# Adding the block sums on GpSimd instead of VectorE in a graph network's edge layers

## What was changed

The addition of a finished block's sums to the rows moves from VectorE's queue to GpSimd's, right behind the low part of the same step. block_sum has four places instead of two, so VectorE may reduce four passes ahead. GpSimd's operation has no scalar factor: the product res_w * dot_scale of the layer is multiplied into the second edge weight WE2 and its bias BE2 once, before the edge layers, also on GpSimd. VectorE's multiplication of RW by DS goes.

```diff
--- before.py
+++ after.py
@@ -52,6 +52,7 @@
 PAIRED = STEPS // 2
 RING = 4
 HELD = 4
+TAKEN = 4
 STAGED = 16
 CHUNKED = TILES // STAGED
 DIAGONAL_AT = 16
@@ -178,7 +179,7 @@
         msg_u = carve([P, 2, UNIT, D])
         rest_u = carve([P, 2, UNIT, D])
         parts_u = carve([P, 3, UNIT, 3, D], bf16)
-        block_sum = carve([P, 2, D])
+        block_sum = carve([P, TAKEN, D])
         packed = carve([P, 2, QUAD, P])
         apart = carve([P, BANK], bf16)
         taken[0] = 0
@@ -499,6 +500,11 @@
 
             return [(m, step - (m // 4 * STEPS + NODE_AT[m % 4])) for m in range(4 * LAYERS)]
 
+        taken_at = {}
+        for l in range(LAYERS):
+            for a, (_, t) in enumerate(PASSES):
+                taken_at[l * STEPS + t // UNIT + 3] = l * len(PASSES) + a
+
         def source_at(i, piece, k):
 
             return 9 * i + SPLITS[i].index((piece, k)) + 1
@@ -798,22 +804,30 @@
                 nc.gpsimd.memset(BE2s[:, :, :], 0.0).then_inc(edge_weights_ready, 1)
                 pool.wait_ge(edge_weights_ready, 11)
                 pool.wait_ge(late, 16 * len(narrow_weights))
+                nc.gpsimd.tensor_tensor(RW[:, :], RW[:, :], DS[:, :], ALU.mult).then_inc(edge_weights_ready, 1)
+                pool.wait_ge(edge_weights_ready, 12)
+                both_halves = WE2[:, :, :, :].rearrange("p l a b -> p l (a b)")
+                nc.gpsimd.tensor_tensor(both_halves, both_halves, bc(RW[:, :], 2, 2 * D), ALU.mult)\
+                  .then_inc(edge_weights_ready, 1)
+                nc.gpsimd.tensor_tensor(BE2[:, :, :], BE2[:, :, :], bc(RW[:, :], 2, D), ALU.mult)\
+                  .then_inc(edge_weights_ready, 1)
+                pool.wait_ge(edge_weights_ready, 14)
                 nc.gpsimd.tensor_copy(BE2p[:, 0, :, :], BE2[:, :, :]).then_inc(edge_weights_ready, 1)
-                pool.wait_ge(edge_weights_ready, 12)
+                pool.wait_ge(edge_weights_ready, 15)
                 nc.gpsimd.tensor_tensor(BE2r[:, :, :], BE2[:, :, :], BE2p[:, 0, :, :], ALU.subtract)\
                   .then_inc(edge_weights_ready, 1)
-                pool.wait_ge(edge_weights_ready, 13)
+                pool.wait_ge(edge_weights_ready, 16)
                 nc.gpsimd.tensor_copy(BE2p[:, 1, :, :], BE2r[:, :, :]).then_inc(edge_weights_ready, 1)
-                pool.wait_ge(edge_weights_ready, 14)
+                pool.wait_ge(edge_weights_ready, 17)
                 nc.gpsimd.tensor_tensor(BE2r[:, :, :], BE2r[:, :, :], BE2p[:, 1, :, :], ALU.subtract)\
                   .then_inc(edge_weights_ready, 1)
-                pool.wait_ge(edge_weights_ready, 15)
+                pool.wait_ge(edge_weights_ready, 18)
                 nc.gpsimd.tensor_copy(BE2p[:, 2, :, :], BE2r[:, :, :]).then_inc(edge_weights_ready, 1)
-                pool.wait_ge(edge_weights_ready, 16)
+                pool.wait_ge(edge_weights_ready, 19)
                 for r in range(3):
                     nc.gpsimd.tensor_copy(BE2s[32 * r:32 * r + 1, :, :], BE2p[32 * r:32 * r + 1, r, :, :])\
                       .then_inc(edge_weights_ready, 1)
-                    pool.wait_ge(edge_weights_ready, 17 + r)
+                    pool.wait_ge(edge_weights_ready, 20 + r)
                 pool.wait_ge(rows_in, len(CHUNKS))
                 nc.gpsimd.tensor_copy(X1[:, :, :], normed).then_inc(first_rows_kept, 1)
 
@@ -830,6 +844,23 @@
                     pool.wait_ge(mid_done, u + 1)
                     nc.gpsimd.tensor_tensor(parts_u[:, u % 3, :, 2, :], rest_u[:, u % 2, :, :],
                                             parts_u[:, u % 3, :, 1, :], ALU.subtract).then_inc(low_done, 1)
+
+                def add_sums(at):
+                    l, a = divmod(at, len(PASSES))
+                    c = PASSES[a][0]
+                    pool.wait_ge(block_taken, at + 1)
+                    if a < NB:
+                        for g, (b0, _) in enumerate(NODE_GROUPS):
+                            if l > 0 and b0 == c:
+                                pool.wait_ge(rows_kept, 4 * (l - 1) + g + 1)
+                        if at == 0:
+                            pool.wait_ge(first_rows_kept, 1)
+                        before = X1
+                    else:
+                        pool.wait_ge(block_out, at - NB + 1)
+                        before = H
+                    nc.gpsimd.tensor_tensor(H[:, c, :], block_sum[:, at % TAKEN, :], before[:, c, :], ALU.add)\
+                      .then_inc(block_out, 1)
 
                 def cast_sources(q):
                     pool.wait_ge(slot_rows_in[q % HELD], 16 * (q // HELD + 1))
@@ -864,6 +895,8 @@
                     if 0 <= s < ALL_STEPS:
                         rest(s)
                         low_part(s)
+                    if s in taken_at:
+                        add_sums(taken_at[s])
                     for m, t in groups_at(s):
                         if m == 4 * LAYERS - 1:
                             continue
@@ -1499,7 +1532,7 @@
                         else:
                             pe.wait_ge(attr_back[q % RING], loads_by(q))
                     if n == 0:
-                        pe.wait_ge(edge_weights_ready, 19)
+                        pe.wait_ge(edge_weights_ready, 22)
                     wait(pe, y_done, n - 1)
                     rows_of = slice(D * (u % 2), D * (u % 2 + 1))
                     nc.tensor.matmul(z_ps[:, n % 2, :], W1Z[rows_of, l, u % 2, :, :], attr_u[rows_of, q % RING, :],
@@ -2225,27 +2258,10 @@
                     def take_sums(at):
                         l, a = divmod(at, len(PASSES))
                         v.wait_ge(scatter_done, l * STEPS + PASSES[a][1] // UNIT + 1)
-                        wait(v, block_out, at - 1)
-                        V.tensor_reduce(block_sum[:, at % 2, :],
+                        wait(v, block_out, at - TAKEN + 1)
+                        V.tensor_reduce(block_sum[:, at % TAKEN, :],
                                         sums_ps[:, at % 2, :].rearrange("p (k d) -> p d k", k=3), AX.X, ALU.add)\
                          .then_inc(block_taken, 1)
-
-                    def add_sums(at):
-                        l, a = divmod(at, len(PASSES))
-                        c = PASSES[a][0]
-                        v.wait_ge(block_taken, at + 1)
-                        if a < NB:
-                            if l == 0:
-                                v.wait_ge(first_rows_kept, 1)
-                            for g, (b0, b1) in enumerate(NODE_GROUPS):
-                                if l > 0 and b0 == c:
-                                    v.wait_ge(rows_kept, 4 * (l - 1) + g + 1)
-                            before = X1
-                        else:
-                            v.wait_ge(block_out, at - NB + 1)
-                            before = H
-                        V.scalar_tensor_tensor(H[:, c, :], block_sum[:, at % 2, :], RW[:, l:l + 1], before[:, c, :],
-                                               ALU.mult, ALU.add).then_inc(block_out, 1)
 
                     def total_rows(m):
                         k, b, _ = group_of(m)
@@ -2309,10 +2325,6 @@
                         v.wait_ge(rows_added, 3)
                         V.tensor_tensor(X[:, b, :], X[:, b, :], X1[:, b, :], ALU.add).then_inc(rows_added, 1)
 
-                    taken_at = {}
-                    for l in range(LAYERS):
-                        for a, (_, t) in enumerate(PASSES):
-                            taken_at[l * STEPS + t // UNIT + 3] = l * len(PASSES) + a
                     for s in range(-2, ALL_STEPS + 12):
                         if s in taken_at:
                             take_sums(taken_at[s])
@@ -2326,8 +2338,6 @@
                             product(s)
                         if 0 <= s + 2 < STEPS:
                             hot_second_half(s + 2)
-                        if s in taken_at:
-                            add_sums(taken_at[s])
                         for m, t in groups_at(s):
                             if t == 0:
                                 total_rows(m)
@@ -2449,8 +2459,6 @@
                         rest_of_rows(l, 3)
                         low_rows(l, 2)
                         low_rows(l, 3)
-                        v.wait_ge(late, 16 * len(narrow_weights))
-                        link(V.tensor_tensor(RW[:, :], RW[:, :], DS[:, :], ALU.mult))
                         edge_layers()
                         return
                     else:
```

## What the kernel has to compute

```python
for l in range(5):
    h = leaky(x @ W1[l] + b1[l]) @ W2[l] + b2[l]
    e = leaky(edge_attr @ We1[l] + be1[l]) @ We2[l] + be2[l]
    msg = h[src] * e * dot_scale[l]
    agg = segment_sum(msg, dst, num_segments=3125)
    out = x + agg * res_w[l]
    x = layernorm(out) * ln_g[l] + ln_b[l]
```

## Where the time went without the edit

| | before |
|---|---|
| time, median of 3 | 2296.25 us |
| profiled execution: time, span | 2297.7 us, 2296.0 us |
| TensorE matmul busy | 1968.5 us (86%) |
| TensorE weight load busy | 1638.1 us (71%) |
| VectorE busy | 1826.6 us (80%) |
| ScalarE busy | 1151.6 us (50%) |
| GpSimd busy | 1587.4 us (69%) |
| chain that ended last, largest shares | POOL 33%, PE 28%, ACT 7%, DVE 6% |

### One profiled run, no edit

The page is one execution under the profiler, slowest core; times in us unless marked ns, Lnnn a source line. Parts: engine busy times, 40 slices in busy tenths (PEclk is TensorE's granted clock), DMA queues, the critical chain, the costliest instruction groups (busy, mean ns, idle before and its releaser), DMA issues.

```text
span 2296.0 us, 62528 instructions
## 1 busy us (share of the span) xinstructions
PE 1968.5 (86%) x23587; PEld 1638.1 (71%) x23588; DVE 1826.6 (80%) x3067; ACT 1151.6 (50%) x2012; POOL 1587.4 (69%) x1466
## 2 busy tenths in 40 slices
PE   2467589779777688888879999999999999999996
PEld 0234488779777476766768887888788888888885
DVE  8888797872443699778879888898889978898886
ACT  3577501111110577777755555555555555555553
POOL 1577777237774377777657777777777777777776
PEclk9998799889889899999999999999999999999998
DMA  6221211102121233333333333333333343333332
GB/s 241 29 27 22 27 28 25 16 3 30 22 28 29 71 113 113 114 113 103 104 116 112 125 125 122 116 117 127 118 126 111 119 132 112 125 112 125 125 125 58
DMA packets 229871, 207.11 MB, mean 90 GB/s; under 512 B 135939, under 2 KB 144387, under 8 KB 228587
## 3 DMA queue, kind: packets, MB, share of 16 engines
q1 hardware_dynamic: 216299, 196.33, 28.6%
q0 software_dynamic: 13312, 7.27, 1.4%
HBM read 151.39 MB, written 52.13 MB: 89 GB/s over the span
## 4 chain that ended last, share of the span: by engine, by line
POOL 33%; PE 28%; ACT 7%; DVE 6%; issue 6%; POOLq 1%; DMA 0%; DVEq 0%; SPq 0%; ACTq 0%
POOL adj L826 15%; POOL adj L831 14%; PE agg_ps L1281 9%; ACT adj L1010 7%; PE e_ps L1516 5%; PE agg_ps L1537 4%; PE agg_ps L1559 4%; PE z_ps L1505 4%; POOL adj L839 2%; POOL X L847 1%; PE e_ps L1321 1%; DVE outs L1964 1%; POOLq L519 1%; POOL X L853 1%; PE z_ps L1313 0%
## 5 line engine op out<-in xcount | busy, mean ns | idle before, releaser
L831 POOL TENSOR_TENSOR adj<-adj 128x512 bf16<-128x512 f32 x410 | 504.4, 1230 | 321.0 <-ACT adj L1010 321.0
L756 POOL DMA_INDIRECT slots<-staged,slot_at x416 | 432.0, 1038 | 194.7 <-issue 132.0
L826 POOL TENSOR_TENSOR adj<-adj 128x512 f32<-128x512 f32 x410 | 531.6, 1297 | 10.1 <-ACT adj L1005 9.8
L1010 ACT ACTIVATE adj<-adj 128x512 bf16<-128x512 f32 x410 | 258.3, 630 | 515.3 <-POOL adj L826 513.3
L1516 PE MATMUL e_ps<-adj 128*128 128x128 f32 x3280 | 447.8, 280 | 7.8 <-DVE adj L2188 4.9
L1516 PEld LDWEIGHTS e_ps<-adj 128*128 128x128 f32 x3280 | 406.5, 192 | 37.6 <-issue 30.5
L2202 DVE SCALAR_TENSOR_TENSOR adj<-adj 128x512 f32<-128x512 f32 x410 | 393.1, 959 | 1.2 <-ACT adj L999 1.2
L1559 PEld LDWEIGHTS agg_ps<-adj 128*128 128x128 fp8e4 x3280 | 260.6, 98 | 168.0 <-issue 159.0
L1537 PE MATMUL agg_ps<-adj 128*128 128x64 bf16 x9840 | 377.2, 193 | 0.0
L1281 PE MATMUL agg_ps<-parts,adj 128*128 128x194 bf16 (+1 forms) x3750 | 337.8, 253 | 43.8 <-ACT parts L1174 43.8
L1537 PEld LDWEIGHTS agg_ps<-adj 128*128 128x128 fp8e4 x9840 | 362.8, 98 | 3.9
(11 more groups left out here) (291 smaller groups left out, 2280.3 us busy)
## 6 DMA issues: line engine op xcount, KB each, us to landing
adj<-turned_attr SPq DMA_DIRECT2D x164, 256.0 KB, 3.0
adj<-hot_sources SPq DMA_DIRECT2D x164, 256.0 KB, 3.6
adj<-hot_targets_in SPq DMA_DIRECT2D x164, 256.0 KB, 2.7
slots<-cat SPq DMA_DIRECT2D x8, 1394.0 KB, 18.1
adj<-slots SPq DMA_DIRECT2D x41, 272.0 KB, 3.5
turned_attr<-adj SPq DMA_DIRECT2D x41, 256.0 KB, 3.5
hot_sources<-adj SPq DMA_DIRECT2D x41, 256.0 KB, 2.0
hot_targets_in<-adj SPq DMA_DIRECT2D x41, 256.0 KB, 2.5
```

The lines of the kernel that those rows point to most:

```text
L756: nc.gpsimd.indirect_dma_start(out=slots, out_offset=bass.IndirectOffsetOnAxis(ap=slot_at[:, t:t + 1], axis=0), in_=staged[:, k % 2, j, :] ...
L826: nc.gpsimd.tensor_tensor(rest_u[:, u % 2, :, :], msg_u[:, u % 2, :, :], parts_u[:, u % 3, :, 0, :], ALU.subtract).then_inc(rest_done, 1)
L831: nc.gpsimd.tensor_tensor(parts_u[:, u % 3, :, 2, :], rest_u[:, u % 2, :, :], parts_u[:, u % 3, :, 1, :], ALU.subtract).then_inc(low_done, 1)
L1010: nc.scalar.activation(parts_u[:, n % 3, :, 1, :], rest_u[:, n % 2, :, :], ACT.Copy)\
```

## On the chip

New time over old: 1.0095, so slower.

The kernel takes 2321.64 us after the change (median of 4 runs, 2316.99 to 2325.90) against 2297.83 us before on the same chip: ratio 1.0095, 95% interval 1.0078 to 1.0111. It is 24 us slower. The profiled execution took 2322.69 us, its span is 2320.6 us.

The account below looks back on a forecast made before the run. The prediction took GpSimd's loop, without slack in the four later edge layers, to bound the kernel; 66 + 10 - 30 - 15 + 1 = +32 us gave 2328 us, range 2285 to 2362.

Parts of the forecast that it names:

- The main cause: Four later edge layers: GpSimd's loop has no slack, so 200 additions of 128x64 lengthen it by 66 us.
- VectorE is not the limit there: Four later edge layers: VectorE is busy 176.70 of 200 us, so taking 97 us of additions off it buys little.
- The size of one addition: On GpSimd, 128x64: an estimated 0.31 us extrapolated from larger operations, 0.33 with the hand-over.
- 10 us for such collisions: Later edge layers: new collisions of GpSimd's additions with VectorE add some 10 us.
- What the shift gives back: Later edge layers: in a longer round VectorE's and GpSimd's operations collide less, taken as -30 us.
- The first edge layer gives back 15 us: First edge layer: VectorE, 91.00 of 100 us busy, is nearer the limit; 50 additions fewer give back perhaps 15 us.
- +66: Later edge layers: two hundred additions at 0.33 us each on GpSimd's loop without slack.
- The weight multiplications: Ahead of the loop: three added operations, made once, about 2 us; the sum has +1.
- The strongest rival: TensorE limits at 3.39 us a step, GpSimd's shrinking operations pay for additions: about 2275 us; faster by over 0.2% had 0.24.

## Looking back

### Why the direction was right, and which terms were not

**The main cause: right.** The 200 additions of the later layers lengthen GpSimd's queue, which had no slack. The forecast said that GpSimd has no slack in the four later edge layers although it shows only 154 of 200 us busy, because each step waits 0.79 us for ScalarE's rounding between GpSimd's two subtractions of 128x512, the rest and the low part, and that additions put into that queue lengthen it. They did: the kernel took 2321.64 us against 2297.83. With the additions alone put back on VectorE it took 2294.56 us, so they are the whole loss. With the addition left on GpSimd but moved by one place, into that wait, it took 2286.54 us; with no addition anywhere 2283.84 us; with each made twice 2380.25 us. The cost is GpSimd time outside the wait for ScalarE. Two sizes in this step were off and did no harm: the forecast took 3.43 us a step and 0.79 us of wait, and in the 1000 us from 1200 on the trace before has 3.30 and 0.74 us. With these, 772.3 us busy and 228.5 us of waiting fill the 1000 us.

**VectorE is not the limit there: right.** It lost 94 us of busy time and fell from 88% to 81% busy between 1400 and 1600 us. With an operation of the old size put back on VectorE beside GpSimd's additions the time was 2323.19 us, no difference from 2321.64 that can be told. Yet its relief is not always worth nothing: with the additions left out of the program altogether the kernel took 2283.84 us, 14 us less than with them on VectorE, and 9 of these lie behind the first 54 steps, where GpSimd's low part fell from a mean of 1.205 to 1.171 us. Beside GpSimd's additions that gain did not show in the time.

**The size of one addition: right bare, too small in place.** The forecast extrapolated 0.31 us from larger operations; the median in the trace is 0.30. But the mean is 0.45 to 0.50 us. Of the 185 additions between 1200 and 2200 us 76 took over 0.34 us, and 72 of these overlap VectorE's leaky operation on 512 columns, which reads two SBUF tensors; of the 109 short ones 6 do. The forecast had 10 us for such collisions. By the steady state, 88.2 us for 185 additions, they cost 0.18 us each, or 35 us for 200.

**What the shift gives back: right in kind, too small.** It was put at 30 us. Rest and low part lost 0.149 and 0.032 us a step, 59 us over 328 steps. The low part's share follows VectorE's load: 1.205 us before, 1.173 after, 1.200 with VectorE's operation put back. The rest's, the larger one, does not. It took 1.285 us when VectorE was relieved and nobody added, 1.286 with the addition inside the wait, and 1.146, 1.139 (VectorE loaded again) and 1.130 us (each addition made twice) with it behind the low part. Why is open between two reasons. One is that the addition in front takes the collision with VectorE's operation in the rest's stead; the other is the forecast's, that a longer round has fewer collisions, for exactly those three kernels have the longer round. The trace after shows that the first is not all of it: between 1200 and 2200 us the 170 rests right behind an addition took 1.122 us in the mean, but the 97 right behind a low part took 1.186, where 272 such rests before took 1.312. No run moved VectorE's operation alone. A second addition cost its full 59 us.

**The first edge layer gives back 15 us: wrong.** VectorE fell from 91.0 to 74.1 us busy in 100 there, but the first 54 steps took 263.4 us instead of 262.4. VectorE's freed time became waiting, the product's wait for the gather on TensorE growing from 38.0 to 61.5 us between 800 and 1150 us. With no addition anywhere the same 54 steps took 258.3 us, so VectorE's relief was worth 4 us by itself and GpSimd's additions took 5 us; these are differences between single profiled executions. The step that failed is the inference from a share of 91% to a limit. What limits this layer stays open.

**The sum.** For the later layers 66 + 10 - 30 = 46 us were forecast and 24 came; for the first layer -15 and about 0 came. The two misses offset each other in part: +32 us against +24 measured. In the later layers the +66 was 60 bare, the 10 was 35, the -30 was -59, and some -13 us that the sum lacked lie in the operations on finished rows, the wait and overlaps, so that the nearness of the total is partly luck. The weight multiplications were put at about 2 us, though the sum has 1; the first rest started 0.5 us later than before.

**The other side.** The strongest rival was that TensorE sets the pace, so that GpSimd's shorter operations pay for the additions (2275 us). Its 989.4 us busy of 1000 before the change, and a third of the chain of waits between 1200 and 2200 us running through matmuls, spoke for it. But TensorE made 12965 matmuls in those 1000 us, and 13057 when the addition stood inside GpSimd's wait, so it had room; after the change it makes 12707, with 988.5 us busy, and no matmul is among the parts of the chain that the profile lists. The share of the chain was no firm sign either: with the additions back on VectorE, at nearly the time of before, each matmul group listed had at most 0.6%. What the rival had right is that GpSimd's operations get shorter (1.295 to 1.146 and 1.205 to 1.173 us), but 59 us did not pay for additions of 98 us.

### What to carry to other kernels

An engine that waits a fixed time for its partner in each round can be full at 77% busy (772.3 us of 1000, and 228.5 us of waits): add up its busy time and that inner wait, and see whether anything is left. Work moved to such an engine should be placed inside the wait; here one place in the program order was worth 35 us, the difference between 1% slower and 0.5% faster than before. And an engine that is not the limit pays back little when it is relieved: here 14 us with the additions gone altogether, and nothing that could be told once GpSimd had them.

### What was unexpected on the hardware

TensorE's busy time hides slack. It was 989.4 us in 1000 with 12965 matmuls and still 988.5 with 12707; even with 12076 it was 973.2. The Trainium skill, "Perfetto Trace Analysis", section "Identifying the Most-Contended Engine", calls the matmul busy share a poor measure of how near that engine is to its peak. The trace agrees; the count of matmuls in a stretch was the better gauge here.

Collisions between VectorE and GpSimd follow the operands. Between 1200 and 2200 us before, GpSimd's rest takes about 1.08 us (161 times) or 1.4 to 1.6 us (140 times), and VectorE's leaky operation 0.68 us or up to 1.6 us. Of the 140 long rests 137 overlap a leaky operation, of the 161 short ones 15. VectorE's product, with one input in PSUM, is never stretched, all 410 lying between 673 and 694 ns after the change:

```profile
L2229 DVE TENSOR_TENSOR adj<-agg_ps,adj x410: 673/691/694, 790.8 to 2300.2; 128x512 f32<-128x512 f32 x137
...
L2235 DVE SCALAR_TENSOR_TENSOR adj<-adj x410: 642/684/1617, 778.3 to 2293.7; 128x512 f32<-128x512 f32 x137
```

The first line is the product, the second the leaky operation. The columns are the shortest, the median and the longest in ns. The Trainium skill, "SBUF — State Buffer", section "Who interferes with whom", states that a VectorE instruction with two SBUF inputs contends with a GpSimd instruction that reads SBUF, and that one with at most one SBUF input, outside the 2-port modes, does not. The trace agrees on both. So the small operation moved to GpSimd takes 0.30 us alone and 0.45 to 0.50 us in place, and the operations behind it may get shorter at the same time.
